# A third product buffer in the scan loops, the last weights centred on GpSimd, and another order at the end of a decoder kernel

## The diff under test

GpSimd's products go round three buffers, the third being `cv`, which is idle there. The centring of the second layer's output weights leaves the attention's VectorE work and becomes `centre_out` on GpSimd, run before the last group's second scan loop; it adds halves down to one column in place of a reduction. The ranking is split: `label` writes the rows' numbers and weights, and `rank` is shortened and comes one batch later. At the end of the program dummy products (`stay_awake`) are put into TensorE's waits, an expert's rows are turned and copied one expert further ahead, the down products are weighted and released by chunks of 128 rows in place of 3 and 2 chunks, and the final norm of one group is interleaved with the adding of the next.

```diff
--- before.py
+++ after.py
@@ -144,6 +144,7 @@
         lent = sb("lent", [128, 3 * TOK])
         driven = lent[:, 0:HALF * TOK].rearrange("p (h t) -> p h t", h=HALF)
         b_sb = lent[:, HALF * TOK:]
+        means = lent[:, 2 * SEQ * ROW:2 * SEQ * ROW + 256].rearrange("p (f n) -> p f n", f=SLICES)
 
         rows = lent[:, 0:2 * SEQ * ROW].rearrange("p (k t r) -> p k t r", k=2, t=SEQ)
         zeros = sb("zeros", [128, HALF * SEQ])
@@ -160,7 +161,8 @@
         rb = part(3072, 1024).rearrange("p (h t) -> p h t", h=HALF)
 
         hs = part(0, 2048).rearrange("p (s h t) -> p s h t", s=2, h=HALF)
-        hc = part(2048, 2048).rearrange("p (s h t) -> p s h t", s=2, h=HALF)
+
+        hc = [part(a, 1024).rearrange("p (h t) -> p h t", h=HALF) for a in (2048, 3072)] + [cv]
 
         gelu = part(0, 2048).rearrange("p (s t) -> p s t", s=4)
         gate_sb = part(2048, 1024).rearrange("p (s t) -> p s t", s=2)
@@ -206,6 +208,7 @@
         ranks = sb("ranks", [128, 2, SEQ, EXPERTS])
         seen = sb("seen", [128, 2, SEQ + 1, EXPERTS])
         apart = sb("apart", [128, 6, SEQ])
+        numbers = sb("numbers", [128, 2, SEQ])
         goal = sb("goal", [128, EXPERTS, CAPACITY // 128], U32)
 
         rl = sb("rl", [128, SEQ, ROUTED + SHARED])
@@ -355,6 +358,26 @@
             pool.wait_ge(S("rest_in"), 16)
             pool.dma_start(moe_in[:, :, :], w_in[:, 0, :, :]).then_inc(S("moe_in0"), 16)
             pool.dma_start(moe_out[:, :, :, :], w_out[:, 0, :, :, :]).then_inc(S("moe_in0"), 16)
+            def centre_out():
+
+
+                pool.wait_ge(S("moe_in1"), 32)
+                for e in range(EXPERTS):
+                    w = moe_out[:, e, :, :]
+                    pool.tensor_tensor(means[:, :, 0:64], w[:, :, 0:64], w[:, :, 64:128], ALU.add).then_inc(S("halved"), 1)
+                    n = 64
+                    while n > 1:
+                        n //= 2
+                        pool.wait_ge(S("halved"), e * 8 + 7 - n.bit_length())
+                        ins = pool.tensor_tensor(means[:, :, 0:n], means[:, :, 0:n], means[:, :, n:2 * n], ALU.add)
+                        ins.then_inc(S("halved"), 1)
+                    pool.wait_ge(S("halved"), e * 8 + 7)
+                    pool.tensor_scalar(means[:, :, 0:1], means[:, :, 0:1], -1.0 / D, None, ALU.mult).then_inc(S("halved"), 1)
+                    pool.wait_ge(S("halved"), e * 8 + 8)
+                    pool.tensor_tensor(w, w, means[:, :, 0:1].broadcast_to([128, SLICES, D]),
+                                       ALU.add).then_inc(S("out_centred"), 1)
+                    pool.wait_ge(S("out_centred"), e + 1)
+
             def scatter(g):
 
 
@@ -370,6 +393,8 @@
                 for l in range(2):
                     turn = g * 2 + l
 
+                    if l and g + 1 == GROUPS:
+                        centre_out()
                     if l and g:
                         scatter(g - 1)
                         pool.wait_ge(S("scattered"), g * 2 * SEQ * 16)
@@ -386,9 +411,9 @@
                     for n in range(NS):
                         pool.wait_ge(S("c_copied"), turn * NS + n + 1)
                         pool.wait_ge(S("scan"), turn * NS + n + 1)
-                        if n >= 2:
-                            pool.wait_ge(S("summed"), turn * (NS + 1) + n)
-                        pool.tensor_tensor(hc[:, n % 2, :, :], hs[:, n % 2, :, :],
+                        if n >= 3:
+                            pool.wait_ge(S("summed"), turn * (NS + 1) + n - 1)
+                        pool.tensor_tensor(hc[n % 3], hs[:, n % 2, :, :],
                                            c_sb[n % 2][:, :].unsqueeze(1).broadcast_to([128, HALF, TOK]),
                                            ALU.mult).then_inc(S("hc"), 1)
                         if n + 3 in POOL_STATES:
@@ -397,7 +422,7 @@
             for e in range(EXPERTS):
                 pool.wait_ge(S("entered"), 3 * e + 3)
                 for c in range(CHUNKS):
-                    pool.wait_ge(S("weighted"), GROUPS * EXPERTS + e * 2 + (1 if c < 3 else 2))
+                    pool.wait_ge(S("weighted"), GROUPS * EXPERTS + e * CHUNKS + c + 1)
                     pool.indirect_dma_start(choices, bass.IndirectOffsetOnAxis(ap=goal[:, e, c:c + 1], axis=0),
                                             ye[e][:, c, :], None, bounds_check=2 * B * L - 1,
                                             oob_is_err=False).then_inc(S("returned"), 16)
@@ -497,7 +522,7 @@
                 def add_up(n):
 
                     for h in range(HALF):
-                        mm = pe.matmul(ps[:, 4 + h, :], ident, seed[:, h, :] if n < 0 else hc[:, n % 2, h, :],
+                        mm = pe.matmul(ps[:, 4 + h, :], ident, seed[:, h, :] if n < 0 else hc[n % 3][:, h, :],
                                        start=(n < 0), stop=(n == NS - 1))
                     mm.then_inc(S("summed"), 1)
 
@@ -858,12 +883,17 @@
                 pe.wait_ge(S("head_r"), g * 2 + 2)
                 pe.matmul(ps[:, 7, :], W("ro"), hT[:, :], start=True, stop=True).then_inc(S("proj_r"), 1)
 
+            stay_awake(4, 4)
             pe.wait_ge(S("res6"), GROUPS)
             pe.matmul(ps[:, CENTRE[6], :], W("center"), res6[:, :], start=True, stop=True).then_inc(S("centred"), 1)
+            stay_awake(4, 2)
             pe.wait_ge(S("squared"), LAST + 1)
             pe.matmul(ps[:, MEAN[6], :], W("mean"), sq[:, :], start=True, stop=True).then_inc(S("var"), 1)
+            stay_awake(4, 6)
             turn_rows(GROUPS - 1)
+            stay_awake(4, 8)
             count(GROUPS - 1)
+            stay_awake(4, 64)
 
 
             def turn_places(e):
@@ -891,24 +921,25 @@
             def down(e):
 
                 pe.wait_ge(S("gelu"), UPS + (e + 1) * SLICES)
-                if e:
-                    pe.wait_ge(S("weighted"), GROUPS * EXPERTS + 2 * e)
                 for c in range(CHUNKS):
+                    n = e * CHUNKS + c
+                    if n >= 2:
+                        pe.wait_ge(S("weighted"), GROUPS * EXPERTS + n - 1)
                     for f in range(SLICES):
-                        mm = pe.matmul(ps[:, 6 + c // 3, c % 3 * D:(c % 3 + 1) * D],
-                                       hidden[e % 2][f][:, c * L:(c + 1) * L], moe_out[:, e, f, :],
+                        mm = pe.matmul(ps[:, 6 + n % 2, 0:D], hidden[e % 2][f][:, c * L:(c + 1) * L], moe_out[:, e, f, :],
                                        start=(f == 0), stop=(f == SLICES - 1))
-                    if c == 2 or c == CHUNKS - 1:
-                        mm.then_inc(S("down"), 1)
+                    mm.then_inc(S("down"), 1)
 
             pe.wait_ge(S("moe_in1"), 32)
-            pe.wait_ge(S("weights_centred"), 2 + EXPERTS)
+            pe.wait_ge(S("out_centred"), EXPERTS)
             turn_places(0)
             up(0)
+            turn_places(1)
             for e in range(EXPERTS):
                 if e + 1 < EXPERTS:
-                    turn_places(e + 1)
                     up(e + 1)
+                if e + 2 < EXPERTS:
+                    turn_places(e + 2)
                 down(e)
 
             for g in range(GROUPS):
@@ -917,17 +948,20 @@
                 elif g == 2:
                     pe.wait_ge(S("gelu"), UPS + EXPERTS * SLICES)
                 pe.matmul(ps[:, g, :], W("center"), x5[:, (g + 1) * TOK:(g + 2) * TOK], start=True, stop=False)
-            for g in range(GROUPS):
-                pe.wait_ge(S(f"landed{g}"), 48)
-                for t in range(SEQ):
-                    for k in range(2):
-                        mm = pe.matmul(ps[:, g, t * L:(t + 1) * L], both[g][:, k, t, :], ident, start=False,
-                                       stop=(k == 1 and t == SEQ - 1))
-                mm.then_inc(S("centred"), 1)
-                pe.wait_ge(S("squared"), norms_before(7, g) + 1)
-                if g == 2:
-                    pe.wait_ge(S("weighted"), GROUPS * EXPERTS + 2 * EXPERTS)
-                pe.matmul(ps[:, 4 + g, :], W("mean"), sq_of[g % 2][:, :], start=True, stop=True).then_inc(S("var"), 1)
+            stay_awake(4, 24)
+            for g in range(GROUPS + 1):
+                if g < GROUPS:
+                    pe.wait_ge(S(f"landed{g}"), 48)
+                    for t in range(SEQ):
+                        for k in range(2):
+                            mm = pe.matmul(ps[:, g, t * L:(t + 1) * L], both[g][:, k, t, :], ident, start=False,
+                                           stop=(k == 1 and t == SEQ - 1))
+                    mm.then_inc(S("centred"), 1)
+                if g:
+                    pe.wait_ge(S("squared"), norms_before(7, g - 1) + 1)
+                    if g == 3:
+                        pe.wait_ge(S("weighted"), GROUPS * EXPERTS + CHUNKS * EXPERTS)
+                    pe.matmul(ps[:, 3 + g, :], W("mean"), sq_of[(g - 1) % 2][:, :], start=True, stop=True).then_inc(S("var"), 1)
 
 
         @block.scalar
@@ -1239,7 +1273,7 @@
                 e, f = divmod(i, SLICES)
```

(105 more changed lines are left out.)

## The program it belongs to

```python
x = _layernorm(x + _L0_attn_ref(...))   # Mamba (selective scan, 16 states) and a mixture of 8 experts, all run
x = _layernorm(x + _L0_xattn_ref(...))  # 16 heads of 8, keys: x and 77 rows of context
x = _layernorm(x + _L0_ffn_ref(...))    # self attention with gated heads
x = _layernorm(x + _L1_attn_ref(...))   # Mamba
x = _layernorm(x + _L1_xattn_ref(...))  # attention over the context, rotary, masked
x = _layernorm(x + _L1_ffn_ref(...))    # top 2 of 8 experts, capacity 640 each

def step(h, inputs):                    # the scan, per state
    h = jnp.exp(dt_t[..., None] * A) * h + (dt_t * x_t)[..., None] * B_t[:, None, :]
    y = jnp.einsum('bds,bs->bd', h, C_t)

# _L1_ffn_ref
exp_rank = jnp.cumsum(exp_mask.reshape(TOP_K * T, N_EXP), axis=0) - 1
exp_mask = exp_mask * (exp_rank < cap)
exp_batches = jnp.einsum('tec,td->ecd', sec_mask, xt)
h = jax.nn.gelu(jnp.einsum('ecd,edf->ecf', exp_batches, c_fc), approximate=False)
exp_out = jnp.einsum('ecf,efd->ecd', h, c_proj)
out = cb_weight.reshape(T, N_EXP * cap) @ exp_out.reshape(N_EXP * cap, d)
```

## Where the time went without the edit

| what | value |
|---|---|
| median of three runs (lowest, highest) | 1756.37 us (1753.9, 1758.76) |
| profiled execution, its span | 1755.18 us, 1753.4 us |
| busy: PE, DVE, ACT, POOL | 1416.1, 930.0, 774.7, 445.4 us |
| chain that ended last: PE, DVE, POOL, ACT | 56%, 20%, 9%, 8% of the span |
| scan, DVE line 1378, x96 | mean 2287 ns |
| product with C, POOL line 391, x128 | mean 2353 ns |
| drive by GpSimd, POOL line 379, x32 | mean 2350 ns |
| drive by VectorE, DVE line 1373 | 1.24 us each in the chain |
| from one scan to the like one four states on, last scan loop | 1519.53 us less 1505.95 us |
| centring of one expert: DVE lines 1572, 1573, 1574 | 686, 170 and 692 ns |
| up and down products of one expert, PE lines 887 and 898 | 4.57 and 4.46 us |
| copies of one expert's rows, DVE line 1804, x2 | 0.89 us |
| scatters of the results, POOL line 401 | one each 1.28 us |
| TensorE's granted clock, 1600 to 1630 us | 0.50 to 0.53 of full speed |

### One profiled run, no edit

The page is one execution under the profiler, slowest core; times in us unless marked ns, Lnnn a source line. Parts: engine busy times, 40 slices in busy tenths (PEclk is TensorE's granted clock), DMA queues, the critical chain, the costliest instruction groups (busy, mean ns, idle before and its releaser), DMA issues.

```text
span 1753.4 us, 20989 instructions
## 1 busy us (share of the span) xinstructions
PE 1416.1 (81%) x8424; PEld 673.2 (38%) x8456; DVE 930.0 (53%) x1462; ACT 774.7 (44%) x1305; POOL 445.4 (25%) x238
## 2 busy tenths in 40 slices
PE   3789878788799887798898887797798776786696
PEld 1234434234244443233344443243244342233574
DVE  4953434966843444956843346956723555943111
ACT  5544334644544435645444435545434335513122
POOL 0720000641800010723700011814500010810242
PEclk8999899999999899999999999999998899997798
DMA  9100000000000000000000000000002000000202
GB/s 266 39 0 0 1 1 1 1 4 4 3 0 1 1 9 5 0 4 7 1 0 1 2 13 0 1 5 1 0 1 97 1 13 1 0 1 2 79 26 87
DMA packets 23906, 29.86 MB, mean 17 GB/s; under 512 B 1926, under 2 KB 20877, under 8 KB 23072
## 3 DMA queue, kind: packets, MB, share of 16 engines
q1 hardware_dynamic: 21216, 20.16, 4.3%
q0 software_dynamic: 2592, 8.35, 1.3%
HBM read 18.54 MB, written 10.56 MB: 17 GB/s over the span
## 4 chain that ended last, share of the span: by engine, by line
PE 56%; DVE 20%; POOL 9%; ACT 8%; issue 5%; DMA 1%; another core or an unknown queue 0%; POOLq 0%; DVEq 0%; SPq 0%
POOL arena L391 7%; PE ps L614 6%; PE ps L597 6%; PE ps L705 6%; DVE arena L1378 6%; PE ps L500 5%; PE ps L728 4%; PE ps L683 4%; PE ps L709 3%; DVE mx L1494 3%; PE ps L887 2%; PE ps L898 2%; ACT arena L1159 2%; POOL lent L379 1%; DVE ps L1373 1%
## 5 line engine op out<-in xcount | busy, mean ns | idle before, releaser
L500 PE MATMUL ps<-arena,pw 128*128 128x512 f32 x512 | 249.0, 611 | 11.8 <-POOL arena L391 11.8
L1378 DVE TENSOR_TENSOR_SCAN arena<-dA,ps 128x1024 f32<-128x1024 f32 x96 | 219.5, 2287 | 3.9 <-POOL arena L391 0.7
L1159 ACT ACTIVATE arena<-ps 128x512 f32<-128x512 f32 (+1 forms) x256 | 136.5, 593 | 141.2 <-PE ps L709 71.5
L365 POOL DMA_INDIRECT slots<-lent,place x32 | 31.6, 986 | 587.9 <-DVE place L1482 579.3
L1494 DVE TENSOR_REDUCE mx<-ps 128x16 f32<-128x2048 f32 (+1 forms) x64 | 119.1, 1865 | 112.9 <-PE ps L683 112.7
L391 POOL TENSOR_TENSOR arena<-arena,sq 128x1024 f32<-128x1024 f32 x64 | 150.6, 2353 | 61.0 <-PE ps L500 38.0
L391 POOL TENSOR_TENSOR arena<-arena,rs 128x1024 f32<-128x1024 f32 x64 | 150.5, 2352 | 14.9 <-DVE arena L1378 14.9
L705 PE MATMUL ps<-shared 32*128 32x512 f32 (+1 forms) x512 | 132.9, 677 | 11.5 <-ACT top_rows L1143 8.2
L500 PEld LDWEIGHTS ps<-arena,pw 128*128 128x128 f32 x512 | 95.5, 193 | 116.1 <-issue 75.8
L1117 ACT ACTIVATE arena<-ps 128x512 f32<-128x512 f32 x128 | 76.3, 597 | 137.6 <-PE ps L614 137.5
L614 PE MATMUL ps<-even_result,moe_in 128*128 128x512 f32 x256 | 134.4, 610 | 0.0
(11 more groups left out here) (380 smaller groups left out, 2261.7 us busy)
## 6 DMA issues: line engine op xcount, KB each, us to landing
slots<-blank SPq DMA_DIRECT2D x1, 2600.0 KB, 34.4
pw<-params SPq DMA_DIRECT2D x1, 2169.0 KB, 12.9
choices<-blank SPq DMA_DIRECT2D x1, 2048.0 KB, 39.2
moe_in<-w_in POOLq DMA_DIRECT2D x1, 2048.0 KB, 16.5
moe_out<-w_out POOLq DMA_DIRECT2D x1, 2048.0 KB, 21.5
moe_in<-w_in SPq DMA_DIRECT2D x1, 2048.0 KB, 7.2
moe_out<-w_out SPq DMA_DIRECT2D x1, 2048.0 KB, 11.7
shared<-choices SPq DMA_DIRECT2D x8, 256.0 KB, 5.2
```

The source lines that it names most:

```text
L500: mm = pe.matmul(ps[:, 4 + h, :], ident, seed[:, h, :] if n < 0 else hc[:, n % 2, h, :], start=(n < 0), stop=(n == NS - 1))
L1159: act.activation(pt[0:keys, u, :], ps[0:keys, 4 + k % 3, :], ACT.Exp, scale=scale).then_inc(S("exp"), 1)
L1378: dve.tensor_tensor_scan(hs[:, n % 2, :, :].rearrange("p h t -> p (h t)"), decays.rearrange("p h t -> p (h t)"), drive.rearrange("p h t -> ...
```

## Forecast, written ahead of the run

Scan loops were taken as bound by VectorE waiting for GpSimd, itself waiting for TensorE to free a product buffer. Loops 15, centring 14 and tail 16 us sum to 45, less two for collisions: 1713 us, range 1699 to 1733.

## Measured

New time over old: 0.9776, so faster.

The changed kernel takes 1716.7 us in the median against 1755.74 us for the kernel before in the same comparison: a ratio of 0.9776, with a 95% interval of 0.9759 to 0.9793. That is 39 us less. The profiled spans differ by 38.3 us, 1753.4 less 1715.1.

The account below looks back on a forecast made before the run.

Parts of the forecast that it names:

- the two microseconds kept for collisions: Whole kernel: two us taken off the summed gain of 45 us for collisions, giving 1713 us.
- The scan loops: Scan loops: a third product buffer removes GpSimd's wait for TensorE; four states take about 12.95 us, not 13.58; 15 us.
- the forecast ring: Scan loops: GpSimd's five operations of 2.35 us per four states, about 12.7 us of VectorE, and two scan output buffers.
- The centring: Last group's cross attention: centring hidden on idle GpSimd shortens two batches from 35.4 us towards group 2's 21.3; 14 us.
- The end of the program: Tail after the last attention: warm TensorE, shorter ranking, reordered expert copies and stores, and final norms together save 16 us.
- Last normalisation and routing at full clock: Tail: fillers bridge TensorE's waits and keep it warm, taking about 2.5 us off.
- Shorter ranking and earlier labels: Tail, before the experts: a shorter ranking and labels written earlier save 2 us.
- First expert: Tail: up products of 7.52 us against 4.58 for the next; half counted, 1.5 us, since 64 fillers may end early.
- Copies behind the down products and stores chunk by chunk: Tail experts: copies moved behind down products, 0.75 us for each of seven, 5 us; GpSimd's last series starts 2 us earlier.
- Final norms: End of the tail: fillers and the new order of the norms give 3.3 us; first adding took 3.79 us at lower clock.

## Afterwards

### Why the prediction was right

The forecast was 1713 us, 1699 to 1733, and the kernel takes 1716.7, 39 us less than before. The main cause is that three pieces were taken off the chain, each of about the size read from the profile of before: the scans' wait behind GpSimd, VectorE's centring of weights, and the copies and late stores at the end. In the profiled spans, which differ by 38.3 us: the third product buffer won 16.5 us in the scan loops, of which 5.3 came back at once; the centring on GpSimd won 11.8; the new order and the dummy products at the end won 14.9. Alone, the third buffer gave a ratio of 0.9903, the centring 0.987, the end 0.9927. That the sum came within 4 us is in part luck: the loops brought 1.5 us more than forecast, the centring 2.2 and the end 1.1 less, and the rotary attentions took back more than the two microseconds kept for collisions.

**The scan loops: right, forecast 15 us, 16.5 measured.** The step was that GpSimd's wait for a free product buffer, not its own work, made VectorE wait, and that four states would then take 12.95 us in place of 13.58. They take 12.98. The sum in time was less exact than that: it called two thirds of 25.4 us of waits 15 us, where they are 17. VectorE's waits for products fell from 25.4 to 8.4 us and GpSimd's 38.0 us of waits for TensorE vanished, with the third buffer alone as well. The waits that are left are of 0.35 us each in the last loop. The timings are those of the forecast ring of GpSimd's five operations and two scan outputs; a third output buffer was not tried.

**What came back in the rotary attentions: missed.** The prediction took two microseconds off for collisions and had nothing for TensorE's clock in stages the change doesn't touch. Those attentions grew by 5.3 us in all, though no instruction of them changed, and by 4.1 us with the third buffer alone. In group 1 the granted clock was 0.50 for 3.4 us of the stage before, on the second half of the queries, and for 6.8 us after, on the scores and the dummy products behind them. TensorE idles 2.2 us ahead of the scores. Bridging that idle time with ten more dummy products in each group took the kernel to 1705.35 us and the four attentions from 208.3 to 201.1 us, with the clock at 1.00 throughout in three of the groups. The Trainium skill says of this, in "TensorE: Matmul & The Clock Gate", section "What's actually happening", that "the default state is throttled, and activity releases the throttle"; the trace agrees in this place, with 0.52 in the very microsecond in which work came back after 2.2 us of idling, and 1.00 throughout where the idling was filled. It does not bear the rule out everywhere: in the kernel before the clock fell to 0.50 at 770.8 us after 7 us in which TensorE idled 0.25 us, and with the third buffer alone the same 2.2 us of idling were followed by full clock. What decides when the clock falls stays open.

**The centring: right in mechanism, 14 us forecast, 11.8 measured.** The two batches shrank from 35.4 to 22.2 us, 13.2 less against 14.1 forecast. The other 1.4 us were lost outside them; in the first products of the attention the clock was 0.50 from 1332 to 1346 us, where it had been for 10.2 us before. With the centring alone moved the whole stage fell by 13.2 us. GpSimd's 35 us of small operations were over long before its scatters, as forecast. The shortfall within the batches is nearly all one collision. These rows of the changed kernel's timeline show it, VectorE's copy of 128x16 beside GpSimd's last addition for an expert:

```profile
1365.28 1.04 POOL L377 TENSOR_TENSOR moe_out<-moe_out,lent 128x512 f32<-128x512 f32 x1
1365.30 1.08 DVE L1545 CAST tops<-mx 128x16 bf16<-128x16 f32 x1
```

The copy took 0.20 us before; here it ends when GpSimd's operation has ended. With the centring alone moved, such a copy took 0.76 us beside a GpSimd addition of 0.72 us that began 0.02 us before it. The Trainium skill, in "SBUF — State Buffer", section "SBUF: two separate sides", calls the port pair that the two engines share "an exclusive lock, not a bandwidth split"; these two pairs agree.

**The end of the program: 16 us forecast, 14.9 measured, with errors that partly cancel.**
- Last normalisation and routing at full clock, 2.5 us: 1.9 measured up to the normed rows (9.04 to 7.16 us).
- Shorter ranking and earlier labels, 2 us: 2.8 from there to the landing of the rows (26.0 to 23.2), with the routing's warm products in it.
- First expert, 1.5 us: 0.5 measured, a third of it. The dummy products (64, "fillers") ended 5.0 us before the rows landed, and the up products took 7.00 us. With 87 in place of 64 they took 4.57.
- Copies behind the down products and stores chunk by chunk, 5 and 2 us: 6.2 and 2.1. An expert takes 9.32 us in place of 10.35, since TensorE no longer waits for VectorE's copies at all.
- Final norms, 3.3 us: 1.7, the term that missed by most. The norms follow each other every 3.05 us in place of 3.60, and the first adding of rows took 2.05 us in place of 3.79; but in the new order TensorE does the second group's adding before the first group's mean, and those rows landed 2.6 us after the first, so the gain of the clock was waited away.

Without any of the fillers at the end the kernel took 1718.66 us, a ratio of 0.9772 that can't be told from the change's 0.9776, and in its profiled execution, the slowest of four, the end took 145.6 us, 9.4 less than the 155.0 of before. So most of the end's gain is the order's; what the fillers add lies between nothing and 5.5 us and was not settled.

**The parts don't add up.** The three ratios measured alone multiply to 0.9703, 52 us of 1756, and together they bring 39. Each part shifts where TensorE's stretches at the lower clock fall in the others' stages: the end's part alone, for one, lengthened the last cross attention by 4.1 us and so brought 12 us where its own stretch won 14.3. In the profiled executions the parts' gains sum to 41.7 us against 38.3, a smaller gap. Why the three together come out lower than their product was not settled beyond that.

### What to carry to other kernels

Where a ring of engines shares two buffers, write down each engine's work per turn and each release: a wait that goes through a third engine costs what a third buffer wins, and such a sum came within 0.03 us for four states here. Work moved off the chain's engine to an idle one was worth about its duration and the slow TensorE work behind it. Then leave a few microseconds for the clock in stages that the change does not touch, and look at short idle stretches ahead of dense TensorE work: fillers paid here where they lasted right up to the moment the work arrived, and those that ended 5.0 us early gave the first expert's products nothing (7.00 us, 6.73 without them).

### What the runs showed of the hardware

- Ten more dummy products of 512 columns in front of each rotary attention took 0.7% off the whole kernel (ratio 0.9704 against 0.9776), while taking out all six groups of fillers at the end did not show in the times (0.9772).
- The clock fell to 0.50 after 7 us in which TensorE idled 0.25 us (kernel before, 770.8 us), and stayed at 1.00 after 2.21 us of idling (third buffer alone, 769.1 us).
- After 64 fillers ended, the granted clock stayed at 1.00 through 5.0 us of idle time and stood at 0.53 in the 5 us in which work came back.
- A cast of 128x16 on VectorE took 1.08 us beside a GpSimd addition of 1.04 us, 0.76 us beside one of 0.72 us, and 0.20 us without. A reduction out of PSUM of 128x1232 took 1.44 us beside such additions as without them.
